# First two layers of a GNN kernel: segment flags, edge rows and weighted values move from SBUF to PSUM

## The diff under test

The flags of a block go to one PSUM tile that holds half of the D rows (HD = D // 2), since all rows are alike; a scan over D rows becomes two scans that read the same half. In the first layer the edge rows z stay in PSUM, where TensorE wrote them, and VectorE adds node rows and gathered rows there. The slope of 0.2 is a ScalarE pass into SBUF (`slope`), and VectorE takes the maximum of the two. The weights and the weighted values go to the same PSUM space (`Vp`), and the sum scan reads them from there and writes SBUF. The edge features are turned and multiplied in sets of 8, 8, 8 and 1 columns instead of 5 times 5. The next block's features wait until the sum scan is over. In the second layer the flags are spread twice per block, once for `spread` and once for `scan` (`flags_again`), and the order of VectorE's and ScalarE's stages changes. `add` in the second layer is unchanged but for its place.

```diff
-        Fl = [accw[:, q * D * CW:(q + 1) * D * CW] for q in range(2)]
+        HD = D // 2
...
                 V = [accw[:, 2 * D * CW + CB * D:2 * D * CW + CB * D + F * CW], hw[:, 2 * F * CW:3 * F * CW]]
-                z = accw[:, 2 * D * CW:2 * D * CW + CB * D].rearrange("p (c d) -> p c d", c=CB)
...
-                w = sb_in(ctx, "t_w", [5 * DE, 5, D])
-                eaT = sb_in(ctx, "t_eaT", [5 * DE, 5 * P])
+                NC8 = P // DE
+                sets = [(c, min(NC8, CB - c)) for c in range(0, CB, NC8)]
+                w = sb_in(ctx, "t_w", [P, NC8, D])
+                eaT = sb_in(ctx, "t_eaT", [P, len(sets) * P])
...
-                ps_t = ps_in(ctx, "t_ps_t", [P, 1024])
-                ps_z = ps_in(ctx, "t_ps_z", [P, 5, 512])
+                ps_t = ps_in(ctx, "t_ps_t", [P, 512])
+                ps_z = ps_in(ctx, "t_ps_z", [P, 2048])
+                ps_f = ps_in(ctx, "t_ps_f", [P, 1024])
...
+                z = ps_z[:, 0:CB * D].rearrange("p (c d) -> p c d", c=CB)
+                zs = accw[:, 0:CB * D].rearrange("p (c d) -> p c d", c=CB)
+                Vp = [ps_z[:, 0:F * CW]]
+                flags_in = ps_f[:, 0:HD * CW].rearrange("p (d c) -> p d c", c=CW)
...
-                            dve.tensor_tensor_scan(Xv[q], Fl[q], Xv[q], 0.0, ALU.add, ALU.max).then_inc(s_R, 1)
+                            dve.tensor_tensor_scan(Xv[q][:, 0:HD * CW], ps_f[:, 0:HD * CW], Xv[q][:, 0:HD * CW], 0.0, ALU.add, ALU.max)
+                            dve.tensor_tensor_scan(Xv[q][:, HD * CW:D * CW], ps_f[:, 0:HD * CW], Xv[q][:, HD * CW:D * CW], 0.0, ALU.add, ALU.max).then_inc(s_R, 1)
                             dve.wait_ge(s_R, g + 1)
                             dve.tensor_copy(x3[1 - q][:, :, 0], x3[q][:, :, CB]).then_inc(s_car, 1)
...
-                            dve.tensor_tensor(z.rearrange("p (j c) d -> p j c d", j=5),
-                                              Xv[q].rearrange("p (d c) -> p c d", c=CW)[:, 1:CW, :].rearrange("p (j c) d -> p j c d", j=5),
-                                              ps_z[:, :, 0:5 * D].rearrange("p j (c d) -> p j c d", c=5), ALU.add).then_inc(s_za, 1)
+                            dve.tensor_tensor(z, z, Xv[q].rearrange("p (d c) -> p c d", c=CW)[:, 1:CW, :], ALU.add).then_inc(s_za, 1)
                             dve.wait_ge(s_za, g + 1)
                             dve.wait_ge(s_g[k % 3], used(k, r, 3) * (16 * CB))
                             dve.tensor_tensor(z, z, G[:, k % 3], ALU.add).then_inc(s_zb, 1)
                             dve.wait_ge(s_zb, g + 1)
-                            dve.scalar_tensor_tensor(z, z, 0.2, z, ALU.mult, ALU.max).then_inc(s_zc, 1)
+                            dve.wait_ge(s_zs, g + 1)
+                            dve.tensor_tensor(z, z, zs, ALU.max).then_inc(s_zc, 1)
                             dve.wait_ge(s_zc, g + 1)
                             dve.tensor_tensor(z, z, bcast(att, 1, CB), ALU.mult).then_inc(s_zd, 1)
...
-                            dve.tensor_tensor_scan(Mb[:, q].rearrange("p h c -> p (h c)"), Fl[q][:, 0:HEADS * CW], L[:, q].rearrange("p h c -> p (h c)"),
+                            dve.tensor_tensor_scan(Mb[:, q].rearrange("p h c -> p (h c)"), ps_f[:, 0:HEADS * CW], L[:, q].rearrange("p h c -> p (h c)"),
                                                    0.0, ALU.add, ALU.max).then_inc(s_M, 1)
                             dve.wait_ge(s_M, g + 1)
                             at_least(dve, s_p, g)
                             dve.tensor_tensor(dl[:], L[:, q, :, 1:CW], Mb[:, q, :, 1:CW], ALU.subtract).then_inc(s_dl, 1)
                             at_least(dve, s_A, g)
-                            dve.tensor_tensor(df[:], Mb[:, q, :, 0:CB], flags[:, 0:HEADS, 1:CW], ALU.add).then_inc(s_d0, 1)
+                            dve.tensor_tensor(df[:], Mb[:, q, :, 0:CB], flags_in[:, 0:HEADS, 1:CW], ALU.add).then_inc(s_d0, 1)
                             dve.tensor_copy(L[:, 1 - q, :, 0], Mb[:, q, :, CB]).then_inc(s_mc, 1)
                             dve.wait_ge(s_d0, g + 1)
                             dve.tensor_tensor(df[:], df[:], Mb[:, q, :, 1:CW], ALU.subtract).then_inc(s_df, 1)
...
-                            v4 = by_head(V, q)
+                            v4 = by_head(Vp, 0)
                             v3 = [v.rearrange("p (d c) -> p d c", c=CW) for v in V]
                             dve.wait_ge(s_p, g + 1)
-                            at_least(dve, s_So, g - 1)
+                            at_least(dve, s_S, g)
+                            dve.tensor_copy(Vp[0].rearrange("p (d c) -> p d c", c=CW)[:, :, 0], v3[1 - q][:, :, CB])
                             dve.tensor_tensor(v4[:, :, 0:C, 1:CW].rearrange("p h k c -> p c h k"), G[:, k % 3].rearrange("p c (h k) -> p c h k", h=HEADS),
                                               v4[:, :, C, 1:CW].rearrange("p h c -> p c h").unsqueeze(3).broadcast_to([P, CB, HEADS, C]),
                                               ALU.mult).then_inc(s_V, 1)
                             dve.wait_ge(s_V, g + 1)
                             dve.wait_ge(s_A, g + 1)
-                            at_least(dve, s_cs, g)
-                            dve.tensor_tensor_scan(V[q], A[q], V[q], 0.0, ALU.mult, ALU.add).then_inc(s_S, 1)
-                            dve.wait_ge(s_S, g + 1)
-                            dve.tensor_copy(v3[1 - q][:, :, 0], v3[q][:, :, CB]).then_inc(s_cs, 1)
+                            at_least(dve, s_So, g - 1)
+                            dve.tensor_tensor_scan(V[q], A[q], Vp[0], 0.0, ALU.mult, ALU.add).then_inc(s_S, 1)
 
                         def body(*at):
                             stage(scores, 0, NCB, *at, unroll=COLS_U)
                             stage(maxima, 0, NCB, *at, unroll=COLS_U)
+                            stage(sums, 0, NCB, *at, unroll=COLS_U)
                             stage(spread, -1, NCB, *at, unroll=COLS_U)
-                            stage(sums, 0, NCB, *at, unroll=COLS_U)
...
                             settle(pe)
-                            for t in range(5):
-                                mm = pe.transpose(ps_t[0:5 * DE, t * P:(t + 1) * P], eab[:, k % 2, t * 5:(t + 1) * 5, :], ident[:])
+                            for t, (c, n) in enumerate(sets):
+                                mm = pe.transpose(ps_t[0:n * DE, t * P:(t + 1) * P], eab[:, k % 2, c:c + n, :], ident[:])
                             mm.then_inc(s_t, 1)
 
                         def feature_rows(g, k, r):
                             pe.wait_ge(s_eaT, g + 1)
-                            at_least(pe, s_za, g)
-                            for t in range(5):
-                                mm = pe.matmul(ps_z[:, t, 0:5 * D], eaT[:, t * P:(t + 1) * P], w[:].rearrange("p t c -> p (t c)"), start=True, stop=True)
+                            at_least(pe, s_S, g)
+                            for t, (c, n) in enumerate(sets):
+                                mm = pe.matmul(ps_z[:, c * D:(c + n) * D], eaT[0:n * DE, t * P:(t + 1) * P],
+                                               w[0:n * DE, 0:n, :].rearrange("p t c -> p (t c)"), start=True, stop=True)
                             mm.then_inc(s_z, 1)
...
-                            at_least(act, s_d0, g - 1)
+                            at_least(act, s_d0, g)
                             settle(act)
-                            act.copy(Fl[q].rearrange("p (d c) -> p d c", c=CW)[:, :, 1:CW], bcast(flp[:, q], 1, D)).then_inc(s_F, 1)
+                            act.copy(flags_in[:, :, 1:CW], bcast(flp[:, q], 1, HD)).then_inc(s_F, 1)
...
                             act.wait_ge(s_t, g + 1)
                             at_least(act, s_z, g)
-                            act.copy(eaT[:], ps_t[0:5 * DE, 0:5 * P]).then_inc(s_eaT, 1)
+                            whole = CB // NC8
+                            n = sets[-1][1]
+                            act.copy(eaT[:, 0:whole * P], ps_t[:, 0:whole * P])
+                            act.copy(eaT[0:n * DE, whole * P:(whole + 1) * P], ps_t[0:n * DE, whole * P:(whole + 1) * P]).then_inc(s_eaT, 1)
+
+                        def slope(g, k, r):
+                            act.wait_ge(s_zb, g + 1)
+                            at_least(act, s_zc, g)
+                            act.activation(zs, z, ACT.Copy, scale=0.2).then_inc(s_zs, 1)
...
-                            act.activation(by_head(V, k % 2)[:, :, C, 1:CW], dl[:], ACT.Exp).then_inc(s_p, 1)
+                            act.activation(by_head(Vp, 0)[:, :, C, 1:CW], dl[:], ACT.Exp).then_inc(s_p, 1)
...
                         def body(*at):
                             stage(node_part, -1, NCB, *at, unroll=COLS_U)
-                            stage(flags, -1, NCB, *at, unroll=COLS_U)
                             stage(features, -1, NCB, *at, unroll=COLS_U)
+                            stage(slope, 0, NCB, *at, unroll=COLS_U)
                             stage(weights, 0, NCB, *at, unroll=COLS_U)
```

(84 more changed lines are left out.)

## The computation

```python
edge_index = jnp.stack([src, dst])
h = jnp.maximum(_layernorm(x, axis=-1), 0.0)
x = x + _L0_gnn_ref(h, edge_index, edge_attr_16, ...)
h = jnp.maximum(_layernorm(x, axis=-1), 0.0)
x = x + _L1_gnn_ref(h, edge_index, ...)
...

# _L0_gnn_ref: attention over the incoming edges of a node
g = jax.nn.leaky_relu(xl[src] + xr[dst] + e, NEG_SLOPE)      # e = edge_attr @ W_e
logits = jnp.einsum('ehc,hc->eh', g, att)
amax = jax.ops.segment_max(logits, dst, num_segments=n)
ex = jnp.exp(logits - amax[dst])
denom = jax.ops.segment_sum(ex, dst, num_segments=n)
msg = xl[src] * (ex / (denom[dst] + 1e-16))[..., None]
out = jax.ops.segment_sum(msg, dst, num_segments=n).reshape(n, HEADS * C) + bias
...

# _L1_gnn_ref: maximum over the incoming edges
edge_features = jnp.concatenate([x_i, x_j - x_i], axis=-1)   # x_i = x[dst], x_j = x[src]
h = jax.nn.relu(edge_features @ W1 + b1)
edge_messages = h @ W2 + b2
out = jax.ops.segment_max(edge_messages, dst, num_segments=x.shape[0])
```

## Baseline

| | |
|---|---|
| time, median of 3 runs | 25864.31 us (25848.13 to 25867.06) |
| profiled execution: time, span | 25839.08 us, 25837.3 us |
| GpSimd (POOL) busy | 18006.9 us, 70% |
| VectorE (DVE) busy | 10808.0 us, 42% |
| TensorE (PE) busy | 8463.0 us, 33% |
| ScalarE (ACT) busy | 6366.5 us, 25% |
| busy POOL / DVE / PE / ACT, 1300 to 9500 us (first layer) | 6316.77 / 3003.72 / 1029.22 / 1477.14 us |
| busy POOL / DVE / PE / ACT, 9500 to 15000 us (most of the second layer) | 4356.76 / 1144.21 / 750.93 / 1562.36 us |

### Profiler output for the unedited kernel

One profiled execution on the slowest core, in us unless ns is written; L12 is line 12 of the kernel. 1 busy time (PEld: TensorE's weight loads), 2 busy tenths in 40 slices (PEclk: granted clock), 3 DMA queues, 4 the chain that ended last, 5 costly groups with the idle time before them and its releaser, 6 DMA issues. The chain is left out here.

```text
span 25837.3 us, 309088 instructions
## 1 busy us (share of the span) xinstructions
PE 8463.0 (33%) x52370; PEld 6993.8 (27%) x52398; DVE 10808.0 (42%) x28574; ACT 6366.5 (25%) x15054; POOL 18006.9 (70%) x16650
## 2 busy tenths in 40 slices
PE   2421111111111111111111110788888874333334
PEld 1210000000000011111111110677777753333333
DVE  4833333333333322222222222666666655444445
ACT  0011111111111112222222221344444431111111
POOL 1067777777777757777777776567777735777773
PEclk7855555555555555555555555788888875555555
DMA  9122222222222212222222221566666662222222
GB/s 415 39 70 67 66 68 67 66 68 67 66 68 66 63 46 63 66 63 66 63 65 65 64 66 48 69 80 82 81 81 81 81 50 49 60 60 60 60 60 36
DMA packets 2547683, 1885.70 MB, mean 73 GB/s; under 512 B 1938980, under 2 KB 2190178, under 8 KB 2524990
## 3 DMA queue, kind: packets, MB, share of 16 engines
q1 hardware_dynamic: 1766052, 1106.91, 19.3%
q0 software_dynamic: 536736, 602.92, 13.2%
q10 hardware_dynamic: 244252, 170.38, 2.3%
HBM read 1244.79 MB, written 635.40 MB: 73 GB/s over the span
## 5 line engine op out<-in xcount | busy, mean ns | idle before, releaser
L891 POOL DMA_INDIRECT rec<-PT,posi x3125 | 3987.8, 1276 | 952.4 <-issue 952.1
L1698 POOL DMA_INDIRECT H<-tab,a_rs x3520 | 3335.7, 948 | 1718.6 <-issue 967.1
L912 POOL DMA_INDIRECT PT<-tab,m_idx x3125 | 3866.5, 1237 | 954.4 <-issue 951.9
L1968 POOL DMA_INDIRECT g_G<-tab,g_rs x3232 | 3055.8, 945 | 1358.2 <-issue 997.3
L912 POOL DMA_INDIRECT PT<-tab,t_idx x3125 | 3268.7, 1046 | 955.8 <-issue 952.2
L2049 PE MATMUL g_ps_a<-g_zr,g_oh 128*128 128x64 f32 x6464 | 1588.2, 428 | 2563.4 <-ACT g_zr L2030 2208.4
L1036 DVE TENSOR_TENSOR ACC<-ACC,PT 128x1600 f32<-128x1600 f32 x125 | 230.3, 1843 | 4699.7 <-DMA PT<-tab,t_idx 4699.7
L2049 PEld LDWEIGHTS g_ps_a<-g_zr,g_oh 128*128 128x128 f32 x6464 | 1440.0, 328 | 2711.8 <-issue 1806.5
L1339 DVE TENSOR_TENSOR ACC<-PT 128x1600 f32<-128x1600 f32 x125 | 396.5, 3172 | 3466.7 <-DMA PT<-tab,m_idx 3466.7
L1102 PE MATMUL t_ps_z<-t_w,t_eaT 80*128 80x320 f32 x1250 | 712.6, 756 | 2651.4 <-ACT t_eaT L1129 2649.1
L1998 DVE TENSOR_TENSOR ACC<-ACC,g_ps_a 128x64 f32 x3232 | 714.6, 221 | 1908.1 <-DVE ACC L1998 1553.5
(11 more groups left out here) (419 smaller groups left out, 24151.1 us busy)
## 6 DMA issues: line engine op xcount, KB each, us to landing
PT<-expand SPq DMA_DIRECT2D x250, 800.0 KB, 5.9
rec<-H SPq DMA_DIRECT2D x88, 1640.0 KB
a_rs<-rec SPq DMA_DIRECT2D x880, 164.0 KB, 5.4
a_row<-keyc SPq DMA_DIRECT2D x880, 128.0 KB
sums<-t_So SPq DMA_DIRECT2D x125, 850.0 KB
expand<-H ACTq DMA_DIRECT2D x80, 1250.0 KB
PT<-in_ea SPq DMA_DIRECT2D x625, 160.0 KB, 5.1
maxima<-m_So SPq DMA_DIRECT2D x125, 800.0 KB
```

Of the source, the lines that this page charges most:

```text
L891: pool.indirect_dma_start(rec, bass.IndirectOffsetOnAxis(ap=self.posi[:, q, t:t + 1], axis=0), rbi[:, q, t, :], None).then_inc(self.s_sc[q ...
L912: pool.indirect_dma_start(G[:, q, c, :], None, table, bass.IndirectOffsetOnAxis(ap=idx[:, q, c:c + 1], axis=0)).then_inc(s_g[q], 16)
L1698: pool.indirect_dma_start(G[:, k, t, 0:D], None, tab3, bass.IndirectOffsetOnAxis(ap=rs[:, k, t, 1:2], axis=0)).then_inc(s_g[k], 16)
L1968: pool.indirect_dma_start(G[:, k, t, :], None, tab3, bass.IndirectOffsetOnAxis(ap=rs[:, k, t, 1:2], axis=0)).then_inc(s_g[k], 16)
```

## On the chip

Change in run time: -8.2%.

The kernel takes 23742.34 us (median of 8 runs, 23731.08 to 23751.14) against 25855.28 us before (8 runs): ratio 0.9183, 95% interval 0.9173 to 0.9193, or 2113 us less.

A forecast was written before the change was run, and what follows sets the result against it. GpSimd's indirect-DMA stream was taken to bound the first two layers; removing two-SBUF VectorE operations would save about 1210 + 590 = 1800 us at best, say 1740, giving 24,120 us, range 24,000 to 24,380.

The forecast's parts named there:

- what bounds the first two layers: First two layers: GpSimd's back-to-back indirect DMAs set the time, idle only for 0.30 us of issue; VectorE waits once per block.
- a gather's excess over 0.94 us: Gathers stretched under VectorE operations on two SBUF inputs: 1297 us excess in the first layer, 962 us in the second.
- the second layer's size: Second layer: both scans stop holding DMAs, saving about 590 us; the two-SBUF addition stays, about 320 us.
- the longer VectorE chain: New waits lengthen VectorE's chain to about 30 of 50 us per block, first layer, 33 of 47, second; under GpSimd's.
- The feared serial chain: Strongest opposite case: PSUM writes and reads serialise chains to some 64 us per block, kernel 26,300 us; chance of slower 0.03.
- the first layer's floor: First layer: 3125 gathers x 1.24 us plus 1875 scatters x 1.27 us = 6256 us, against a stage of 7553 us.
- its own sum: Saving over the first two layers: about 1210 + 590 = 1800 us at best, say 1740.

## Afterwards

### Why the forecast had the cause right and the size short

The main cause of the measured outcome: in the first two layers GpSimd writes indirect DMAs back to back and sets the time, and VectorE's long operations with two SBUF inputs held those DMAs. With one input in PSUM they do not. GpSimd's busy time on these DMAs fell by 1817 us, and the two layers' gathers by 1227 and 590 us. The SBUF page of the Trainium skill (SBUF — State Buffer, section "Who interferes with whom") says that a VectorE instruction with two SBUF inputs contends with a GpSimd instruction that reads SBUF, and that one with at most one, outside the two-port modes, does not; the traces agree, with 3.67 us for a gather under a 3.84 us scan of two SBUF inputs and 0.96 to 0.98 us under the same scan with one input in PSUM.

**Right: what bounds the first two layers.** The forecast took GpSimd's stream as the limit and a gather's excess over 0.94 us as the prize. Putting only the weighted values back into SBUF lengthened the first layer's gathers by 569 us; putting only the flags back, with the scans still halved, lengthened those of the two layers by 212 and some 405 us. The rest of the gain is in parts that no run put back alone: the three passes of 1.82 us over the edge rows, and the halving of the scans. In the trace of the kernel before, the excess of the long DMAs can be put down to the VectorE operation that ended 0.7 to 0.8 us before each. In the first layer that gives 342 us for the scan of the node rows, 332 for the sum scan, 254 for the multiplication, 296 for the three passes and 8 for the short operations, 1232 us in all, close to the 1227 gained. The two scans of the second layer make 608 us. By this count the halving is worth some 130 and 200 us, an estimate (342 - 212 and 608 - 405). The first of the three passes costs the most where a gather starts right with it:

```profile
6142.69 1.83 DVE L1036 TENSOR_TENSOR ACC<-ACC,PT 128x1600 f32<-128x1600 f32 x1 [38.14 <-DMA PT<-tab,t_idx]
6142.74 2.59 POOL L912 DMA_INDIRECT PT<-tab,t_idx  x1 [0.30 <-issue]
...
6144.55 1.82 DVE L1038 SCALAR_TENSOR_TENSOR ACC<-ACC 128x1600 f32<-128x1600 f32 x1
...
6145.64 1.56 POOL L912 DMA_INDIRECT PT<-tab,t_idx  x1 [0.30 <-issue]
```

**Right: the second layer's size.** It was put at 590 us, with 320 us of excess left to an unchanged addition that reads two SBUF operands. It gained 590 us, and that addition holds a gather in every block for 317 us in all. This remainder varies: in the runs on the second chip, where the experiments were made, it is 230 to 242 us, since a gather that starts 0.05 us after the addition loses 2.9 us (it takes 3.89) and one that starts 1.3 us after it loses 1.7.

**Right: the longer VectorE chain costs nothing.** The forecast put VectorE's chain at about 30 us of a block in the first layer and 33 in the second. VectorE waits 3244 us in 125 blocks, 26 us each, for the first layer's gathers, so its chain takes about 25 us of 51; in the second layer it waits 15.5 us of 47, which leaves 31. GpSimd's idle time stayed at issue. The feared serial chain of 64 us per block, and a kernel of 26,300 us, did not come.

**Right in sum, not in its parts: the first layer's floor.** The forecast expected the layer to end 75 us above GpSimd's floor of 6256 us, 25 for slower DMAs and 50 for two-input operations of 0.26 us that stay. It ended 70 us above. But the longest gather there is 0.998 us, so the short operations cost next to nothing, and the 70 us are a mean of 0.950 us for a gather and 0.978 for a scatter, with 0.305 of issue, where the floor had 0.94, 0.97 and 0.30. The two errors cancel, which is luck.

**The step that failed: the sum held only the two layers that the diff touches.** It put every other stage at no change, without a reason. The third layer, with the same source, took 285 us less (4838 to 4553 us for its gathers); with that layer as before, the time would have been 24,027 us, inside the forecast range. Before the change VectorE waited there for its own instructions: 781 us of issue waits ahead of one row, up to 12.5 us each, with 546 instruction packets, and TensorE waited 615 us for that row. After it the three are 172 us, 11 packets and 23 us. The change added 94 instructions ahead of that loop. Adding 94 one-column memsets to the kernel before, at a point where VectorE waits anyway and with nothing else changed, took 292 us off it (25794 to 25503 us) and left 11 packets; adding 162 to the changed kernel, so that the loop stood 256 instructions from its old place, brought back exactly 546 packets and a span of 4887 us, 304 us more than the 4583 us of a changed kernel without such memsets on the same chip. The Trainium skill (Runtime: NRT & Kernel Launch, section "Instruction fetch mechanics") says that an engine other than TensorE holds two blocks of 256 instructions, and that a taken branch to outside them fetches the block anew. The runs agree with a period of 256, but a shorter one that divides it would give the same; they do not show how many blocks are held. VectorE's loop has 278 instructions before the compiler's additions, so by that page, as an estimate, it fits two blocks at most places and touches a third at others. Which of these places the compiled loop had was not read.

TensorE's granted clock in the third layer follows the place too: 0.88 before and 0.91 after; on the second chip 0.92 with the 94 memsets and 0.87 with the 162. These are means over stretches at the two levels, 1.2 and 2.4 GHz. Since the memsets moved VectorE's code alone, the clock is no separate cause, but no run shows how much of the 285 us comes by way of it; TensorE's busy time there fell by 72 us, from 4069 to 3996.

The ledger: 1227 + 590 + 285 = 2102 us for the three stages in the profiled executions, whose spans differ by 2089 us, the rest of the kernel having taken 13 us more; the medians differ by 2113. Of the 373 us that the forecast was short, 285 are the third layer, and 77 are the first two layers' 1817 against 1740: the forecast had put its own sum at 1800 us at best and taken 60 off.

### To carry to other kernels

Where GpSimd's indirect DMAs set the time, list VectorE's operations longer than a microsecond that read two SBUF tensors and move one input to PSUM, even if VectorE's own chain gets longer, as long as it stays under GpSimd's time per block (25 of 51 us here); where PSUM is short, cutting such an operation in two already recovers part (1.0 of 2.7 us for a scan here). Before a change of a large looped program is costed, read the instruction queue's packets stage by stage: a loop that refetches its code each round can gain or lose by any edit ahead of it. So check untouched stages against the same stage before, and separate the two effects by padding the code.

### What was unexpected of the hardware

- A stage with unchanged code gained 285 us from 94 instructions added ahead of its loop. Each bad round cost about 5.6 us of VectorE time ((781.3 - 172.2) / 108 rounds of the loop), of which 2.6 us (285 / 108) lengthened the stage. A bad round fetched about 5 packets of 8.2 KB (535 packets more; 4.47 MB in 546).
- A DMA held by a long two-input operation ends 0.68 to 0.83 us after that operation's end, for operations of 1.8 to 3.8 us: 0.69 after the multiplication and 0.80 after the sum scan in the run with the values in SBUF, 0.81 after a pass of 1.83 us in the kernel before. Half scans cost 1.7 us per pair where one scan of twice the length cost 2.7.
- The multiplication of 1600 values took 1.82 us with one input and the output in PSUM, and 3.28 us with all of it in SBUF, with the same access pattern; the scans took the same time either way (3.84 us).
